# Attention's output bias: its parts made by ScalarE and GpSimd instead of VectorE, first maxima ahead of k's remainders, bias and idle products placed in PE's waits

## The chip, the cores and the metric

One core of one Trainium2 chip runs the whole program. The time is device microseconds of one execution; before and after are each run several times, and the medians are compared. Engines: PE (TensorE), DVE (VectorE), ACT (ScalarE), POOL (GpSimd), and SP (SyncE), which here only issues transfers.

## The reference, cut to what matters

```python
def attention(query, key, value):                 # 16 sequences of 128 rows, 256 wide, 16 heads of 16
    Q, K, V = query @ Wq + bq, key @ Wk + bk, value @ Wv + bv
    attn = softmax(einsum('bhqd,bhkd->bhqk', Q, K) / 4)
    return einsum('bhqk,bhkd->bhqd', attn, V) @ Wo + bo

x = x + tanh(g_xattn) * attention(layernorm(x), ctx, ctx)
x = x + tanh(g_ffn) * moe(layernorm(x))           # router, top 33 rows per expert, 8 experts, scatter-add
```

All of it is float32. The bias of v is added once, with the output bias: since each row of the softmax sums to 1, the kernel uses bv @ Wo + bo.

## The kernel before, in words

Each engine has its own program, written out by hand in the order in which it runs; the engines meet at named semaphores only (`wait_ge`, `then_inc`). There is no scheduler: what stands ahead in an engine's program runs first, and an instruction that waits holds all behind it on its engine.

Float32 products are made from parts. A number is split into a high part (rounded to fp32r or bf16) and the remainder, and products are summed over pairs of parts. ACT usually makes the high part by a copy (`high_*`), DVE the remainder (`rest_*`, `low_*`), POOL the last part.

Stage A projects q, k and v for pairs of sequences (8 pairs, two per round, PE's L1428 to L1432), adds the biases, splits the results in three (`rest_qk`, `rest_v` on DVE, `middle_qk`, `middle_v` on ACT, the lowest part on POOL at L625) and stores q's and k's parts in DRAM. SP loads them again as stacks (`qst`, `kst`, L364), one per batch (= sequence).

Stage B takes the 16 batches one step each, in rounds of four. For batch b: `scores` (PE L1505) makes q by k in four groups of four heads, `maxima` (DVE L1088) reduces each group to row maxima, `turn_maxima` (PE L1533) transposes the maxima of the batch, `row_max` (ACT L794) and `low_max` (DVE L1142) make two parts of them in `mrow`; `scores_t` (PE L1543, L1544) makes the transposed scores less the maxima, `weights` (ACT L815) takes the exponential, `high_weights` (ACT L823) and POOL (L639) make its two parts `p_hi`, `p_lo`, `values` (PE L1563, L1564) multiplies with v. Later steps normalise, transpose and project the output (`project_o`, which first adds the output bias by a product of `half_row` with `bo_parts`), add the residual, and make the router's logits. A group of scores takes the place of the group two before, so PE waits for the maxima (`max_done`); four groups of exponentials fill the ring `p32`.

The change is where stage A ends and stage B begins. In the last half round of stage A, PE already makes batch 0's scores, and DVE takes their maxima among the last remainders (L1088 among L1070 and L1079). Behind stage A, PE turns batch 0's maxima, makes bv @ Wo (L1617), and goes on with batch 1's scores. DVE subtracts the router's row means (L1197 to L1199), makes mrow's low part, takes two maxima of batch 1, adds bo to the product (`bo_all`, L1205), and makes `bo_parts`: 128 rows, the upper 64 with the rounded bias (L1206), the lower 64 with the remainder (L1207); `half_row` holds 2/128 everywhere, so that a product over the 128 rows gives their sum. Then `step_b` begins with batch 1's last two maxima. ACT loads its table for tanh and exp in between (L845) and rounds Wo (L713).

`idle_products` (L1477) are products whose results nothing reads, 512 or fewer columns each; the kernel has them at its start and around the router's sort, where PE would have nothing to do.

Of the kernel before, what the change touches and what calls it, by code (L numbers as in the profile page):

```python
# [128 lines left out]
def build(nc, x, ctx, g_x, g_f, Wq, bq, Wk, bk, Wv, bv, Wo, bo, router, w1, b1, w2, b2, out):  # L129
# [5 lines left out]
    def sem(name):  # L135
        sems[name] = es.enter_context(nc.semaphore(name))
        return sems[name]
# [25 lines left out]
    bias_t = keep("bias_t", [P, 3 * KD], F32)  # L163
    bv_wide = keep("bv_wide", [P, KD, P], F32)
    bo_all = keep("bo_all", [P, D], F32)
    bo_parts = keep("bo_parts", [P, D], F32R)
    half_row = keep("half_row", [P, P], F32R)
    gates = keep("gates", [P, 2], F32)
# [137 lines left out]
    bv_ready, bv_done = sem("bv_ready"), sem("bv_done")  # L306
    eps_ready, gates_ready, const_tr, const_ready = (sem(n) for n in ("eps_ready", "gates_ready", "const_tr", "const_ready"))
    w_hi_ready, bo_ready, head_ready = (sem(n) for n in ("w_hi_ready", "bo_ready", "head_ready"))
    wq_lo_ready, wk_lo_ready, wv_lo_ready, wo_lo_ready = (sem(n) for n in ("wq_lo_ready", "wk_lo_ready", "wv_lo_ready", "wo_lo_ready"))
    dve_step, pool_step = sem("dve_step"), sem("pool_step")  # L310

# [43 lines left out]
    def f32(ap):  # L355
        return ap.bitcast(F32)
# [212 lines left out]
    def _(pool):  # L569
# [63 lines left out]
        def stage_b(i):  # L633
            for u in range(4):
                b, r = 4 * i + u, u % 2
                for g in range(NG):
                    pool.wait_ge(phi_ready, NG * b + g + 1)
                    heads = slice(GH * g, GH * g + GH)
                    pool.tensor_tensor(p_lo[r][:, heads, :], p32[:, g], p_hi[r][:, heads, :],  # L639
                                       ALU.subtract).then_inc(plo_ready, 1)  # L640

        rounds(pool, NB // 4, stage_b)


# [62 lines left out]
    def _(act):  # L707
# [117 lines left out]
        def step_b(i, u):  # L825
            weights(i, u, 0)
            high_o(*shift(i, u, -3))
            x2t_out(*shift(i, u, -4), 4, D)
            high_weights(i, u, 0)
            weights(i, u, 1)  # L830
            high_weights(i, u, 1)
            weights(i, u, 2)
            row_max(*shift(i, u, 1))
            high_weights(i, u, 2)
            weights(i, u, 3)
            high_weights(i, u, 3)

        def stage_b(i):
            for u in range(4):
                step_b(i, u)  # L840

        row_max(0, 0)
        middle_v(NP // 2 - 1, 1)
# [171 lines left out]
    def _(dve):  # L1015
        step = Steps(dve, dve_step)
        dve.memset(eps[:], EPS).then_inc(eps_ready, 1)
        dve.wait_ge(ident_ready, 1)
        dve.tensor_copy(ident_b[:], ident[:])
        dve.tensor_scalar(half_row[:], ident[:], 0.0, 2.0 / P, ALU.mult, ALU.add)  # L1020
# [61 lines left out]
        def maxima(i, u, g):  # L1082
            b = 4 * i + u
            if within(b, NB):
                if g == 0:
                    need(dve, mt_done, b - 1)
                dve.wait_ge(s_done, NG * b + g + 1)
                dve.tensor_reduce(mneg[u % 2][:, GH * g:GH * g + GH], ps[:, 5 + g % 2, :].rearrange("p (h t) -> p h t", h=GH),  # L1088
                                  AX, ALU.max, negate=True).then_inc(max_done, 1)
# [24 lines left out]
        def stage_a(i):  # L1114
            last = is_known(i) and i == NP // 2 - 1
            for r in range(2):
                if not last:
                    means_in(r, stats_in(i + 1, r))
                if not (last and r):
                    low_in(i + r, 1 - r, 1)  # L1120
                    low_in(i + r, 1 - r, 0)
                if not last:
                    norm_in(i + 1, r, roots_in(i + 1, r))
                if last and r:
                    maxima(0, 0, 0)
                    maxima(0, 0, 1)
                rest_qk(i, r, 0)
                if last and r:
                    maxima(0, 0, 2)
                rest_qk(i, r, 1)  # L1130
                if last and r:
                    maxima(0, 0, 3)
                rest_v(i, r)

        step.rounds(NP // 2, stage_a, 4, tail=1)
# [57 lines left out]
            for b in range(first, last):  # L1193
                dve.bn_aggr(mean_var2[:, b, :], stats2[:, b, :]).then_inc(ln2_stats, 1)

        dve.wait_ge(small_landed, 16 * 6)
        step.then_wait(dve.tensor_reduce(router_mean[:, 0:1], router_rows[:], AX, ALU.add))  # L1197
        step.then_wait(dve.tensor_scalar(router_mean[:, 1:2], router_mean[:, 0:1], 1.0 / D, None, ALU.mult))
        dve.tensor_scalar(router_rows[:], router_rows[:], router_mean[:, 1:2], None, ALU.subtract).then_inc(router_ready, 1)  # L1199
        low_max(0, 0)  # L1200
        maxima(0, 1, 0)
        maxima(0, 1, 1)

        dve.wait_ge(bv_done, 1)
        step.then_wait(dve.tensor_tensor(bo_all[:], ps[:, 7, D:2 * D], bo_all[:], ALU.add))  # L1205
        step.then_wait(dve.tensor_copy(bo_parts[:], bo_all[:]))  # L1206
        dve.tensor_tensor(bo_parts[P // 2:, :], bo_all[P // 2:, :], f32(bo_parts[P // 2:, :]), ALU.subtract).then_inc(bo_ready, 1)  # L1207

        def step_b(i, u):
            further, ahead, back, before, out_, routed = (shift(i, u, k) for k in (2, 1, -1, -2, -3, -4))  # L1210
# [212 lines left out]
    def _(pe):  # L1423
# [184 lines left out]

        scores(0, 0, 2)
        scores(0, 0, 3)  # L1610
        turn_maxima(0, 0)

        pe.wait_ge(bias_ready, 1)
        pe.wait_ge(bv_ready, 1)
# [1 line left out]
        for k in range(KD):  # L1616
            ins = pe.matmul(ps[:, 7, D:2 * D], bv_wide[:, k, :], wraw[:, 3, k, :], start=(k == 0), stop=(k == KD - 1))  # L1617
        ins.then_inc(bv_done, 1)
        scores(0, 1, 0)
        scores(0, 1, 1)  # L1620
        pe.wait_ge(head_ready, 1)
# [225 lines left out]
```

## Time and profile before

| | |
|---|---|
| runs of the kernel, us | 405.58, 409.21, 407.96; median 407.96 |
| the profiled execution, us | 409.09, its span 407.3 |
| granted clock, mean over the span | 0.977 |
| busy: PE, DVE, ACT, POOL | 93%, 74%, 64%, 45% of the span |
| stage A, about 9 to 57 us | PE projects without a pause but one around 18 |
| stage B, about 59 to 166 us | 16 batches |
| router, sort and gather, about 166 to 188 us | |
| experts, about 188 to 381 us | PE busy throughout |
| scatter and output, to the end | |

The time of a run is some 1.8 us longer than the span that the profile shows. In the rows further down, times are microseconds from the span's start, and a row of a timeline gives start, length, engine, line, operation, what it writes and reads, and in brackets how long the engine sat idle before it and what ended that. The granted clock is 1.00 at 2.4 GHz and 0.50 at 1.2 GHz.

### The profile page before, as it was taken

Reading aid. Unit: us, or ns where it says so; the run is one execution under the profiler, and the core shown is the slowest. Engines: PE = TensorE matmul, PEld = TensorE weight load, DVE = VectorE, ACT = ScalarE, POOL = GpSimd, SP = SyncE. Lnnn points to the kernel's source line nnn. Section 1 sums busy time; section 2 is a strip of 40 time slices with the busy share of each in tenths; the row PEclk is TensorE's granted clock in tenths of the full one; section 3 lists DMA queues with packets and bytes.
Section 4 is the critical chain, followed back from the end, with each engine's and each line's share of the span. In section 5 each row is a group of like instructions: output and inputs, shape, how many; then the busy total and the mean of one; then the engine's idle time right before and its main releaser. Section 6 shows DMA issues by size and latency. Waiting matters only on the chain.

```text
span 407.3 us, 10993 instructions
## 1 busy us (share of the span) xinstructions
PE 379.3 (93%) x3788; PEld 362.2 (89%) x3788; DVE 302.6 (74%) x689; ACT 259.4 (64%) x478; POOL 182.2 (45%) x164
## 2 busy tenths in 40 slices
PE   5899978999999998779899999999999999999996
PEld 4799977888988887459899999999999999999896
DVE  5699977899889888687937649293764829389586
ACT  4488977888888889998515445251544525152595
POOL 1456676877877877668350311305040130500044
PEclk9989995899999999999999999999999999999999
DMA  7647899666757580102058531404132140300023
GB/s 220 210 143 226 257 263 260 159 165 186 193 161 203 148 287 28 41 6 103 4 171 171 183 103 38 168 0 147 59 103 103 44 162 0 103 2 1 6 87 118
DMA packets 44101, 51.21 MB, mean 126 GB/s; under 512 B 3655, under 2 KB 37925, under 8 KB 44069
## 3 DMA queue, kind: packets, MB, share of 16 engines
q1 hardware_dynamic: 42980, 49.74, 41.8%
q10 hardware_dynamic: 1088, 1.05, 0.9%
q8 instruction: 19, 0.31, 0.4%
q14 instruction: 14, 0.11, 0.1%
HBM read 36.95 MB, written 8.45 MB: 111 GB/s over the span
## 4 chain that ended last, share of the span: by engine, by line
PE 73%; DVE 12%; ACT 7%; issue 4%; DMA 2%; POOL 1%; DVEq 0%; SPq 0%; ACTq 0%; POOLq 0%
PE ps L1428 19%; PE ps L1432 18%; PE ps L1430 18%; DVE mneg L1088 5%; PE ps L1505 3%; PE ps L1707 2%; PE ps L1791 2%; PE ps L1447 2%; PE ps L1543 1%; PE ps L1544 1%; PE ps L1697 1%; ACT x2n L862 1%; PE ps L1606 1%; DVE o L1166 1%; ACT p L815 1%
## 5 line engine op out<-in xcount | busy, mean ns | idle before, releaser
L666 POOL TENSOR_TENSOR w_lo<-w1raw,w_hi 128x2048 fp32r<-128x2048 f32 x7 | 36.6, 5229 | 119.4 <-ACT w_hi L896 119.4
L639 POOL TENSOR_TENSOR p_lo<-p,p_hi 128x512 f16<-128x512 f32 x64 | 74.3, 1167 | 22.3 <-ACT p_hi L823 21.8
L958 ACT ACTIVATE h<-ps,const_t 128x528 f32<-128x528 f32 x64 | 44.8, 700 | 39.0 <-PE ps L1432 35.2
L1428 PE MATMUL ps<-xs_hi,w_hi 128*128 128x264 f32 x256 | 52.5, 284 | 1.5 <-ACT h L958 1.2
L1428 PE MATMUL ps<-h_hi,w_hi 128*128 128x264 f32 x256 | 52.9, 288 | 0.0
L1432 PE MATMUL ps<-xs_hi,w_lo 128*128 128x264 f32 x256 | 52.6, 284 | 0.0
L1430 PE MATMUL ps<-xs_lo,w_hi 128*128 128x264 f32 x256 | 52.5, 284 | 0.0
L1430 PE MATMUL ps<-h_lo,w_hi 128*128 128x264 f32 x256 | 52.2, 285 | 0.0
L1432 PE MATMUL ps<-h_hi,w_lo 128*128 128x264 f32 x256 | 52.1, 285 | 0.0
L901 ACT ACTIVATE w_hi<-w2raw 128x2048 fp32r<-128x2048 f32 x7 | 13.4, 1920 | 58.4 <-PE ps L1432 58.4
L1396 DVE TENSOR_SCALAR xsel<-ps,const_t 128x528 f32 (+1 forms) x16 | 12.3, 768 | 48.1 <-PE ps L1432 48.0
L1377 DVE TENSOR_TENSOR h_lo<-h,h_hi 128x528 fp32r<-128x528 f32 x64 | 46.3, 723 | 2.2
L1088 DVE TENSOR_REDUCE mneg<-ps 128x4 f32<-128x512 f32 x64 | 43.4, 684 | 4.9 <-PE ps L1505 4.1
L815 ACT ACTIVATE p<-ps 128x512 f32<-128x512 f32 x64 | 37.8, 591 | 7.4 <-PE ps L1544 7.1
L1428 PEld LDWEIGHTS ps<-xs_hi,w_hi 128*128 128x128 f32 x256 | 39.8, 188 | 2.2 <-issue 1.7
L823 ACT ACTIVATE p_hi<-p 128x512 f16<-128x512 f32 x64 | 40.2, 629 | 1.1
L1432 PEld LDWEIGHTS ps<-xs_hi,w_lo 128*128 128x128 f32 x256 | 39.9, 188 | 0.0
L1428 PEld LDWEIGHTS ps<-h_hi,w_hi 128*128 128x128 f32 x256 | 39.8, 189 | 0.0
L1430 PEld LDWEIGHTS ps<-xs_lo,w_hi 128*128 128x128 f32 x256 | 39.7, 188 | 0.0
L1430 PEld LDWEIGHTS ps<-h_lo,w_hi 128*128 128x128 f32 x256 | 39.7, 188 | 0.0
L1432 PEld LDWEIGHTS ps<-h_hi,w_lo 128*128 128x128 f32 x256 | 39.7, 188 | 0.0
L1376 DVE CAST h_hi<-h 128x528 fp32r<-128x528 f32 x64 | 28.8, 451 | 14.5 <-ACT h L958 13.8
(205 smaller groups left out, 1040.8 us busy)
## 6 DMA issues: line engine op xcount, KB each, us to landing
w1raw<-in_L_ffn_w_dram SPq DMA_DIRECT2D x8, 1024.0 KB, 5.0
w2raw<-in_L_ffn_w_dram SPq DMA_DIRECT2D x8, 1024.0 KB, 5.1
vring<-vparts SPq DMA_DIRECT2D x8, 400.0 KB, 3.4
qk_scratch<-qparts SPq DMA_DIRECT2D x16, 192.0 KB, 2.4
qk_scratch<-kparts SPq DMA_DIRECT2D x16, 192.0 KB, 2.5
qst<-qk_scratch SPq DMA_DIRECT2D x16, 192.0 KB, 3.0
kst<-qk_scratch SPq DMA_DIRECT2D x16, 192.0 KB, 3.5
hot_t<-rank_rows SPq DMA_DIRECT2D x8, 264.0 KB
```

Of the source, the lines that this page charges most:

```text
L639: pool.tensor_tensor(p_lo[r][:, heads, :], p32[:, g], p_hi[r][:, heads, :], ALU.subtract).then_inc(plo_ready, 1)
L666: pool.tensor_tensor(w1_lo[:], w1raw[:], f32(w1_hi[:]), ALU.subtract).then_inc(w1lo_ready, W1_PIECES)
L815: act.activation(p32[:, g].rearrange("p h t -> p (h t)"), ps[:, g % 2, :], ACT.Exp, scale=float(DK) ** -0.5).then_inc(exp_done, 1)
L823: act.activation(p_hi[r][:, GH * g:GH * g + GH, :], p32[:, g], ACT.Copy).then_inc(phi_ready, 1)
L901: act.activation(w2_hi[:], w2raw[:], ACT.Copy).then_inc(w2hi_ready, 2)
L958: act.activation(h32[m % 2][:], ps[:, 2 * (m % 2):2 * (m % 2) + 2, 0:HALF], ACT.Gelu, bias=b1_col(e, m)).then_inc(gelu_done, 1)
L1088: dve.tensor_reduce(mneg[u % 2][:, GH * g:GH * g + GH], ps[:, 5 + g % 2, :].rearrange("p (h t) -> p h t", h=GH), AX, ALU.max, negate=True) ...
L1376: step.then_wait(dve.tensor_copy(h_hi[:, m], h32[m % 2][:]))
L1377: dve.tensor_tensor(h_lo[:, m], h32[m % 2][:], f32(h_hi[:, m]), ALU.subtract).then_inc(hlo_ready, 1)
L1428: pe.matmul(outs[j], hi, rhs_hi[j], start=first, stop=False)
L1430: pe.matmul(outs[j], hi, rhs_lo[j], start=False, stop=False)
L1432: ins = pe.matmul(outs[j], lo, rhs_hi[j], start=False, stop=last)
```

## The change

Five edits. (1) `bo_parts` is no longer made by DVE. DVE only adds the bias (`bo_sum`); ACT, behind batch 0's step, copies `bo_all` with a scale per row that is 0 for the upper 64 rows and 1 for the lower 64 (`low_rows`, two memsets of DVE at the start); POOL, behind batch 1's low parts, subtracts that copy from `bo_all`. So the upper rows now hold the rounded bias as before, and the lower rows the remainder. (2) In stage A's last half round DVE takes the fourth maximum ahead of k's remainder. (3) DVE makes mrow's low part and two maxima ahead of the router operations, which now stand behind the bias sum. (4) PE makes bv @ Wo ahead of the turn of batch 0's maxima instead of behind it. (5) PE has two idle products of 512 columns ahead of that turn and two behind it.

```diff
--- before.py
+++ after.py
@@ -163,6 +163,7 @@
     bias_t = keep("bias_t", [P, 3 * KD], F32)
     bv_wide = keep("bv_wide", [P, KD, P], F32)
     bo_all = keep("bo_all", [P, D], F32)
+    low_rows = keep("low_rows", [P, 1], F32)
     bo_parts = keep("bo_parts", [P, D], F32R)
     half_row = keep("half_row", [P, P], F32R)
     gates = keep("gates", [P, 2], F32)
@@ -306,6 +307,7 @@
     bv_ready, bv_done = sem("bv_ready"), sem("bv_done")
     eps_ready, gates_ready, const_tr, const_ready = (sem(n) for n in ("eps_ready", "gates_ready", "const_tr", "const_ready"))
     w_hi_ready, bo_ready, head_ready = (sem(n) for n in ("w_hi_ready", "bo_ready", "head_ready"))
+    bo_sum, bo_high, rows_ready = sem("bo_sum"), sem("bo_high"), sem("rows_ready")
     wq_lo_ready, wk_lo_ready, wv_lo_ready, wo_lo_ready = (sem(n) for n in ("wq_lo_ready", "wk_lo_ready", "wv_lo_ready", "wo_lo_ready"))
     dve_step, pool_step = sem("dve_step"), sem("pool_step")
 
@@ -638,6 +640,9 @@
                     heads = slice(GH * g, GH * g + GH)
                     pool.tensor_tensor(p_lo[r][:, heads, :], p32[:, g], p_hi[r][:, heads, :],
                                        ALU.subtract).then_inc(plo_ready, 1)
+                if is_known(b) and b == 1:
+                    pool.wait_ge(bo_high, 1)
+                    pool.tensor_tensor(bo_parts[:], bo_all[:], f32(bo_parts[:]), ALU.subtract).then_inc(bo_ready, 1)
 
         rounds(pool, NB // 4, stage_b)
 
@@ -838,6 +843,10 @@
         def stage_b(i):
             for u in range(4):
                 step_b(i, u)
+                if is_known(i) and i == 0 and u == 0:
+                    act.wait_ge(bo_sum, 1)
+                    act.wait_ge(rows_ready, 1)
+                    act.activation(bo_parts[:], bo_all[:], ACT.Copy, scale=low_rows[:, 0:1]).then_inc(bo_high, 1)
 
         row_max(0, 0)
         middle_v(NP // 2 - 1, 1)
@@ -1015,6 +1024,8 @@
     def _(dve):
         step = Steps(dve, dve_step)
         dve.memset(eps[:], EPS).then_inc(eps_ready, 1)
+        step.then_wait(dve.memset(low_rows[:], 0.0))
+        dve.memset(low_rows[P // 2:, :], 1.0).then_inc(rows_ready, 1)
         dve.wait_ge(ident_ready, 1)
         dve.tensor_copy(ident_b[:], ident[:])
         dve.tensor_scalar(half_row[:], ident[:], 0.0, 2.0 / P, ALU.mult, ALU.add)
@@ -1127,9 +1138,8 @@
                 rest_qk(i, r, 0)
                 if last and r:
                     maxima(0, 0, 2)
+                    maxima(0, 0, 3)
                 rest_qk(i, r, 1)
-                if last and r:
-                    maxima(0, 0, 3)
                 rest_v(i, r)
 
         step.rounds(NP // 2, stage_a, 4, tail=1)
@@ -1193,18 +1203,16 @@
             for b in range(first, last):
                 dve.bn_aggr(mean_var2[:, b, :], stats2[:, b, :]).then_inc(ln2_stats, 1)
 
+        low_max(0, 0)
+        maxima(0, 1, 0)
+        maxima(0, 1, 1)
+
+        dve.wait_ge(bv_done, 1)
         dve.wait_ge(small_landed, 16 * 6)
+        dve.tensor_tensor(bo_all[:], ps[:, 7, D:2 * D], bo_all[:], ALU.add).then_inc(bo_sum, 1)
         step.then_wait(dve.tensor_reduce(router_mean[:, 0:1], router_rows[:], AX, ALU.add))
         step.then_wait(dve.tensor_scalar(router_mean[:, 1:2], router_mean[:, 0:1], 1.0 / D, None, ALU.mult))
         dve.tensor_scalar(router_rows[:], router_rows[:], router_mean[:, 1:2], None, ALU.subtract).then_inc(router_ready, 1)
-        low_max(0, 0)
-        maxima(0, 1, 0)
-        maxima(0, 1, 1)
-
-        dve.wait_ge(bv_done, 1)
-        step.then_wait(dve.tensor_tensor(bo_all[:], ps[:, 7, D:2 * D], bo_all[:], ALU.add))
-        step.then_wait(dve.tensor_copy(bo_parts[:], bo_all[:]))
-        dve.tensor_tensor(bo_parts[P // 2:, :], bo_all[P // 2:, :], f32(bo_parts[P // 2:, :]), ALU.subtract).then_inc(bo_ready, 1)
 
         def step_b(i, u):
             further, ahead, back, before, out_, routed = (shift(i, u, k) for k in (2, 1, -1, -2, -3, -4))
@@ -1608,7 +1616,6 @@
 
         scores(0, 0, 2)
         scores(0, 0, 3)
-        turn_maxima(0, 0)
 
         pe.wait_ge(bias_ready, 1)
         pe.wait_ge(bv_ready, 1)
@@ -1616,6 +1623,9 @@
         for k in range(KD):
             ins = pe.matmul(ps[:, 7, D:2 * D], bv_wide[:, k, :], wraw[:, 3, k, :], start=(k == 0), stop=(k == KD - 1))
         ins.then_inc(bv_done, 1)
+        idle_products(2, 0, 4 * P)
+        turn_maxima(0, 0)
+        idle_products(2, 1, 4 * P)
         scores(0, 1, 0)
         scores(0, 1, 1)
         pe.wait_ge(head_ready, 1)
```

What this makes of DVE's program from the end of stage A to the start of stage B's first step. `mneg` are the maxima (one row with x2 is two groups), `krest` and `vrest` the remainders of k and v, `mrow` the maxima's low part. Before:

```order
L1070 SCALAR_TENSOR_TENSOR krest_108<-ps,bias_t,kparts_114 128x256
L1088 TENSOR_REDUCE mneg_162<-ps 128x4 [waits s_done]
L1079 TENSOR_TENSOR vrest_110<-ps,vparts 128x512 [waits v_lo,v_hi]
L1197 TENSOR_REDUCE router_mean<-router_rows 8x1 [waits small_landed]
L1198 TENSOR_SCALAR router_mean<-router_mean 8x1 [waits dve_step]
L1199 TENSOR_SCALAR router_rows<-router_rows,router_mean 8x256 [waits dve_step]
L1142 TENSOR_TENSOR mrow_164<-ps,mrow_164 16x128 [waits mhi_ready]
L1088 TENSOR_REDUCE mneg_163<-ps 128x4 [waits s_done] x2
L1205 TENSOR_TENSOR bo_all<-ps,bo_all 128x256 [waits bv_done]
L1206 CAST bo_parts<-bo_all 128x256 [waits dve_step]
L1207 TENSOR_TENSOR bo_parts<-bo_all,bo_parts 64x256 [waits dve_step]
L1088 TENSOR_REDUCE mneg_163<-ps 128x4 [waits s_done] x2
```

Now, from the third and fourth maxima of batch 0 on:

```order
L1099 TENSOR_REDUCE mneg_163<-ps 128x4 [waits s_done] x2
L1081 SCALAR_TENSOR_TENSOR krest_109<-ps,bias_t,kparts_115 128x256 [waits k_lo,k_hi]
L1081 SCALAR_TENSOR_TENSOR krest_109<-ps,bias_t,kparts_115 128x256
L1090 TENSOR_TENSOR vrest_111<-ps,vparts 128x512 [waits v_lo,v_hi]
L1152 TENSOR_TENSOR mrow_165<-ps,mrow_165 16x128 [waits mhi_ready]
L1099 TENSOR_REDUCE mneg_164<-ps 128x4 [waits s_done] x2
L1212 TENSOR_TENSOR bo_all<-ps,bo_all 128x256 [waits small_landed,bv_done]
L1213 TENSOR_REDUCE router_mean<-router_rows 8x1
L1214 TENSOR_SCALAR router_mean<-router_mean 8x1 [waits dve_step]
L1215 TENSOR_SCALAR router_rows<-router_rows,router_mean 8x256 [waits dve_step]
L1099 TENSOR_REDUCE mneg_164<-ps 128x4 [waits s_done] x2
```

The fourth maximum moved ahead of the two krest rows, the router's three rows from ahead of mrow to behind the bias sum, and the two bo_parts rows are gone.

PE's program at the same place: `wraw,bv_wide` is bv @ Wo, `ident,mneg` the turn of the maxima, `head_row,ident_b` idle products, `qst` and `kst` rows with `kst` first are scores. Before, from batch 0's third group of scores on:

```order
L1505 MATMUL ps<-kst_153,qst_149 128x128 [waits max_done]
L1505 MATMUL ps<-kst_153,qst_149 128x128 x3
L1505 MATMUL ps<-kst_153,qst_149 128x128 [waits max_done]
L1505 MATMUL ps<-kst_153,qst_149 128x128 x3
L1533 MATMUL ps<-ident,mneg_162 16x128 [waits max_done]
L1617 MATMUL ps<-wraw,bv_wide 128x256 [waits w_landed3,bv_ready,bias_ready]
L1617 MATMUL ps<-wraw,bv_wide 128x256
L1505 MATMUL ps<-kst_154,qst_150 128x128 [waits max_done,stack_landed1]
L1505 MATMUL ps<-kst_154,qst_150 128x128 x3
L1505 MATMUL ps<-kst_154,qst_150 128x128 [waits mrow_ready,max_done]
L1505 MATMUL ps<-kst_154,qst_150 128x128 x3
L1543 MATMUL ps<-qst_149,kst_153 128x128 [waits mrow_ready,head_ready]
```

Now, from its fourth group on:

```order
L1513 MATMUL ps<-kst_154,qst_150 128x128 [waits max_done]
L1513 MATMUL ps<-kst_154,qst_150 128x128 x3
L1624 MATMUL ps<-wraw,bv_wide 128x256 [waits w_landed3,bv_ready,bias_ready]
L1624 MATMUL ps<-wraw,bv_wide 128x256
L1485 MATMUL ps<-head_row,ident_b 128x512 x2
L1541 MATMUL ps<-ident,mneg_163 16x128 [waits max_done]
L1485 MATMUL ps<-head_row,ident_b 128x512 x2
L1513 MATMUL ps<-kst_155,qst_151 128x128 [waits max_done,stack_landed1]
L1513 MATMUL ps<-kst_155,qst_151 128x128 x3
L1513 MATMUL ps<-kst_155,qst_151 128x128 [waits mrow_ready,max_done]
L1513 MATMUL ps<-kst_155,qst_151 128x128 x3
L1551 MATMUL ps<-qst_150,kst_154 128x128 [waits mrow_ready,head_ready]
```

The bias products changed places with the turn, and the turn stands between two pairs of idle products.

ACT's program from the third group's high part of batch 0 to batch 1's first exponential. Before:

```order
L823 ACTIVATE p_hi_158<-p_157 128x512 [waits exp_done]
L815 ACTIVATE p_157<-ps 128x512 [waits st_done]
L823 ACTIVATE p_hi_158<-p_157 128x512 [waits exp_done]
L815 ACTIVATE p_157<-ps 128x512 [waits plo_ready,st_done]
L823 ACTIVATE p_hi_159<-p_157 128x512 [waits exp_done]
```

Now:

```order
L828 ACTIVATE p_hi_159<-p_158 128x512 [waits exp_done]
L820 ACTIVATE p_158<-ps 128x512 [waits st_done]
L828 ACTIVATE p_hi_159<-p_158 128x512 [waits exp_done]
L849 ACTIVATE bo_parts<-bo_all,low_rows 128x256 [waits rows_ready,bo_sum]
L820 ACTIVATE p_158<-ps 128x512 [waits plo_ready,st_done]
L828 ACTIVATE p_hi_160<-p_158 128x512 [waits exp_done]
```

The copy of the bias stands between the two batches. On POOL the subtraction stands likewise behind the second four `p_lo` and ahead of the third.

## Rows read from the trace of the kernel before

**Rows 1.** The chain that ended last, 57 to 67 us (start, us, what).

```profile
57.77 0.87 DVE krest L1070 x2
...
59.23 0.60 DVE vrest L1079
...
60.36 0.34 DVE router_rows L1199
...
60.73 0.29 DVE mrow L1142
...
62.83 1.21 DVE bo_parts L1206
...
64.06 1.34 DVE bo_parts L1207
...
65.43 1.30 DVE mneg L1088 x2
...
66.87 0.37 PE ps L1533
```

**Rows 2.** PE's timeline, around the first turn and around the router's sort.

```profile
59.38 0.27 PE L1533 MATMUL ps<-ident,mneg 128*16 128x128 f32 x1 [2.03 <-DVE mneg L1088]
59.53 1.10 PE L1617 MATMUL ps<-wraw,bv_wide 128*128 128x256 f32 x4
...
168.84 1.02 PE L1477 MATMUL ps<-head_row,ident_b 128*128 128x512 bf16 x4
171.29 0.33 PE L1683 MATMUL ps<-ident,score 128*128 128x128 f32 x1 [1.43 <-DVE score L1281]
```

**Rows 3.** Stretches: length, busy us of PE, PEld, DVE, ACT, POOL; clock; DMA.

```profile
18.00:20.00 2.00, 1.20 (x8) 0.89 (x8) 1.96 (x6) 1.82 (x5) 0.00 (x0) 0.93 0.31 104
...
58.00:60.00 2.00, 0.62 (x3) 0.56 (x4) 2.00 (x5) 0.98 (x4) 1.78 (x2) 1.00 1.05 334
60.00:62.00 2.00, 1.75 (x16) 1.39 (x16) 1.82 (x6) 1.97 (x4) 1.68 (x2) 0.67 1.01 197
...
74.00:76.00 2.00, 1.98 (x39) 1.73 (x37) 1.58 (x4) 1.97 (x5) 1.78 (x2) 0.91 0.16 27
...
170.00:172.00 2.00, 0.70 (x4) 0.45 (x5) 1.14 (x5) 2.00 (x7) 0.75 (x2) 1.00 0.00 0
```

**Rows 4.** ACT's timeline: two row maxima, and the first exponential of batches 0 to 3.

```profile
59.69 0.27 ACT L794 ACTIVATE mrow<-ps 16x128 bf16<-16x128 f32 x1 [0.39 <-PE ps L1533]
...
62.63 0.60 ACT L815 ACTIVATE p<-ps 128x512 f32<-128x512 f32 x1
...
67.28 0.27 ACT L794 ACTIVATE mrow<-ps 16x128 bf16<-16x128 f32 x1 [1.20 <-PE ps L1533]
...
70.39 0.60 ACT L815 ACTIVATE p<-ps 128x512 f32<-128x512 f32 x1 [0.57 <-PE ps L1544]
...
76.23 0.60 ACT L815 ACTIVATE p<-ps 128x512 f32<-128x512 f32 x1
...
81.02 0.60 ACT L815 ACTIVATE p<-ps 128x512 f32<-128x512 f32 x1
```

**Rows 5.** SP's queue: k's last store, batch 3's k stack; below, that stack's landing.

```profile
61.78 1.23 SPq L470 DMA_DIRECT2D qk_scratch<-kparts  x2
...
65.26 1.35 SPq L364 DMA_DIRECT2D kst<-qk_scratch  x3
...
DMA to landing us min/median/max: 3.6/3.6/4.8
```

**Rows 6.** POOL's timeline: k's last part, and Wo's low part.

```profile
59.38 1.16 POOL L625 TENSOR_TENSOR kparts<-krest,kparts 128x512 bf16<-128x512 f32 x1
...
62.61 1.27 POOL L586 TENSOR_TENSOR w_lo<-wraw,w_hi 128x512 fp32r<-128x512 f32 x1 [0.89 <-ACT w_hi L713]
```

**Rows 7.** Lines L866 (ACT) and L653 (POOL): count, duration min/median/max, first and last start.

```profile
L866 ACT ACTIVATE tok_hi<-x2n x16: 399/401/433, 165.7 to 184.5; 128x256 fp32r<-128x256 f32 x16
...
L653 POOL TENSOR_TENSOR tok_lo<-x2n,tok_hi x16: 724/730/743, 166.1 to 185.0; 128x256 fp32r<-128x256 f32 x16
```

More of the change, by code:

```diff
@@ L1194, in row_means @@
                 dve.bn_aggr(mean_var2[:, b, :], stats2[:, b, :]).then_inc(ln2_stats, 1)
[L1196 to L1199, printed above, removed]
         low_max(0, 0)
@@ L1204, in _ @@
         dve.wait_ge(bv_done, 1)
-        step.then_wait(dve.tensor_tensor(bo_all[:], ps[:, 7, D:2 * D], bo_all[:], ALU.add))
-        step.then_wait(dve.tensor_copy(bo_parts[:], bo_all[:]))
-        dve.tensor_tensor(bo_parts[P // 2:, :], bo_all[P // 2:, :], f32(bo_parts[P // 2:, :]), ALU.subtract).then_inc(bo_ready, 1)
+        dve.wait_ge(small_landed, 16 * 6)
+        dve.tensor_tensor(bo_all[:], ps[:, 7, D:2 * D], bo_all[:], ALU.add).then_inc(bo_sum, 1)
+        step.then_wait(dve.tensor_reduce(router_mean[:, 0:1], router_rows[:], AX, ALU.add))
+        step.then_wait(dve.tensor_scalar(router_mean[:, 1:2], router_mean[:, 0:1], 1.0 / D, None, ALU.mult))
+        dve.tensor_scalar(router_rows[:], router_rows[:], router_mean[:, 1:2], None, ALU.subtract).then_inc(router_ready, 1)
         def step_b(i, u):
```

## The prediction

> **What bounds the kernel now.** I read the chain of waits first, between 57 and 67 us, where the projections (stage A) end and the attention loop (stage B) begins. There the chain runs through VectorE almost alone [rows 1]: krest, a maximum, vrest, three router operations, mrow, two maxima, the sum of the output bias, its two parts, two more maxima, and only then PE's turn of the second batch's maxima at 66.87. The two bias parts take 62.83 to 65.43, 2.60 us, in the middle of it (bo_parts twice). Second, PE's timeline [rows 2]: it sat idle for 2.03 us ahead of the first turn of maxima at 59.38, and the bias products come only behind that turn. Third, the stretches with the granted clock [rows 3]: PE was busy for 0.62 of the 2 us from 58 to 60, and the clock, 1.00 until then, averages 0.67 from 60 to 62; it is back at 0.91 in 74 to 76. In between it was at the lower of its two levels, 1.2 GHz. If the mean of each stretch is a mix of 1.0 and 0.5, it fell at about 60.7 and rose at about 74.4, nearly 14 us. Fourth, ScalarE's timeline [rows 4], because every batch of stage B shows there as four exponentials: batch 0 starts at 62.63, batch 1 at 70.39, batch 2 at 76.23, batch 3 at 81.02. So batch 0 took 7.76 us, batch 1 5.84 and batch 2, with the clock back, 4.79. The reader is to see two losses: a wait of ScalarE (1.20 us at 67.28, for PE, which waited for VectorE), and a batch that is slow because PE is.
>
> **The change, part by part.** All of it lies between 57 and 74 us; nothing behind it gets other work, and the loads there wait for steps, not for times.
>
> Maxima ahead of krest. The fourth maximum of batch 0 takes krest's place at 57.77 and ends 0.69 later, 58.45, so PE turns the maxima at about 58.6 instead of 59.38. Krest comes one maximum (0.60) later, vrest keeps its time since the order of two operations is only swapped [rows 1]. Behind krest hang ScalarE's middle part of k and, right behind it on its queue, mrow. Before mrow ScalarE waited 0.39 for PE [rows 4]; now it waits for krest: 59.69 - 0.39 + 0.60 = 59.9, done at 60.2. So this edit alone gains nothing for mrow (0.2 lost); and ScalarE's work behind it, up to the first exponential, moves by 0.0 to 0.2, and I take 62.8 for that exponential. The store of k's parts waits for krest too, through GpSimd, whose part of k starts at 59.38 now [rows 6]; 0.6 more ends it at about 61.1, and SyncE issues that store at 61.78 anyway [rows 5]. That edit costs the loads nothing.
>
> Router operations behind the bias sum. They stood ahead of mrow's low half, from vrest's 59.23 + 0.60 to 60.73, 0.90 us [rows 1]. That half now starts when ScalarE's mrow is done, 60.2: 0.5 earlier. The 0.90 comes back two maxima later.
>
> Bias parts off VectorE: 2.60 less ahead of the last two maxima. The turn of batch 1's maxima so moves by -0.5 + 0.9 - 2.6 = -2.2, from 66.87 to 64.7. Bounds: -2.6 if the router operations find a gap, -1.1 if one of them is held for 1.1 us (below).
>
> ScalarE's copy. It reads 128x256 with a scale per row. Copies of that size to fp32r take 0.40 [rows 7]; at most I allow the 0.60 of an exponential twice as wide [rows 4]; I take 0.40, the nearest in size. It stands between batch 0 and batch 1 on the engine that sets the pace there, so it counts in full. Its input is ready at about 62, five microseconds ahead.
>
> GpSimd's subtraction. Like the 128x256 subtractions that take 0.73 [rows 7], it stands behind batch 1's low parts and ahead of batch 2's. Nothing waits for its result until the first output projection, in batch 3. It delays batch 2's low parts by up to 0.73; the values' products of batch 2 stand a batch behind, so I count zero, and 0.73 at worst.
>
> Bias and idle products on PE. The two bias products moved into the wait (1.10 us by their row) and four idle products at about 0.25 each [rows 2] fill most of 57.2 to 59.3. Two stand between the turn and batch 1's first scores, 0.5 us; those scores are wanted at 60.5, so they are covered. VectorE's two added memsets stand at the very start, where it waits for GpSimd's identity; I count 0 (0.1 at worst).
>
> The sum: with the clock kept, batch 0 and batch 1 go at ScalarE's pace, 4.79 each, as batch 2 did. Batch 1 starts at 62.8 + 4.79 + 0.40 = 68.0 (70.39 now: 2.4 gained), batch 2 at 72.8 if nothing else holds it (76.23 now: 3.4 gained). What is late next is a transfer: batch 3's k stack is issued at 65.26 and the 1.35 behind it and lands 3.6 to 4.8 later [rows 5], so at 70 to 71. PE needs it ahead of batch 1's last scores, which ScalarE wants at 68.0 + 3 x 1.2 = 71.6; scores and products take it 0.7, so 71.7: 0.1 lost. That store and load hang on stage A and don't move, so they cap the gain: batch 2 can't start before some 72, 4.2 earlier. I take **3.3 us**. The profiled execution took 409.09 (span 407.3, 1.8 around it), 1.1 above the median of the runs, 407.96. The sum gives 405.8 against its own execution and 404.7 against the median. I don't know how long the low clock lasted in the others, so I put 0.3 of the gain aside: **405.0**.
>
> A rule that speaks against the change: the bias parts took 1.21 and 1.34 while GpSimd worked from 62.61 to 63.88 [rows 1, 6]. The Trainium skill (SBUF — State Buffer, "Who interferes with whom") says that VectorE in its two-port modes, or with two SBUF inputs, and GpSimd lock each other out for a whole instruction. By it the moved router subtraction, due at 62.5 to 62.9, could stand until 63.9 behind GpSimd's weight part; at 60.36 it took only 0.34 although GpSimd's kparts ran until 60.54 [rows 1, 6], so the trace does not bear that out for this operation. By the row the sum stands; by the rule it is the third rival.
>
> **Rivals.** 1. The clock falls all the same, a little later. For it: by the sum above PE still waits in pieces of some 0.8 us: from batch 1's first scores to mrow's low part (60.5), then for the first exponential (done at 62.8 + 0.6 = 63.4), then for the turn at 64.7, and at 18 to 20 the clock began to fall with 1.20 of 2 us busy [rows 3]. Against it: from 170 to 172 PE was busy for 0.70 of 2 us, with an idle piece of 1.43, and kept 1.00 [rows 2, 3]. Then PE runs the same products at the same low clock as now, but from 2.2 earlier; and since the clock comes back no earlier than now, up to half of that 2.2 is lost again. Gain 1.1 to 2.2, 406.3.
> 2. The change doesn't carry through: the gain stays in batches 0 and 1 and is lost to GpSimd's added subtraction (0.7) and a late stack (up to 0.7 if it lands at 71 and ScalarE runs earlier than I think). Gain about 1.9, 406.1.
> 3. The router subtraction is held by GpSimd until 63.9: 1.1 on VectorE. The turn comes at 65.8 instead of 64.7; ScalarE wants it at 62.8 + 2.4 + 0.5 = 65.7, so only 0.1 to 0.4 is lost: 405.3.
> 4. Slower: the clock falls later still, once batch 2 has begun, when output products have joined and PE is the engine with the most work. A stretch as long as now, 14 us, in which PE bounds every batch costs half of it, 7; less the 3.3 won before, it is 3.7 slower, 411.6. It decides from the point where more than half of that stretch falls behind batch 2's start. For it: 14 us is what the clock needed last time. Against: at 74 to 76 it rose while PE was busy without a pause, and nothing in this change opens a gap there.
>
> **How the numbers follow.** Forecast (clock kept, 3.3 less the caution) 0.52; rival 1 0.27; rival 2 0.10; rival 3 0.06; rival 4 0.05. About 1% (4.1 us, 403.9 and 412.0) is what a measurement of this kernel can tell from no change. The forecast lies 1.1 short of it; three in ten of its own cases pass it (the cap of 4.2, and runs of before that spread from 405.58 to 409.21), 0.16; with the little that the others add, faster 0.20. Rival 4 reaches 412 in under half its cases, and some drift of the chip is left: slower 0.04. Within 1%: 0.76. The range reaches down to the cap and some spread below it (407.96 - 4.2 = 403.8, and 1 for the spread: 402.8) and up to rival 1's smallest gain with the same spread (406.9 + 0.9 = 407.8).
>
> **What would show it.** Right: the granted clock stays at 1.00 from 56 to 76 us; PE's first turn of maxima at about 58.6 and second at about 64.7; ScalarE's row maximum of batch 1 without its wait of 1.20; batch 1 starting at 68.0, batch 2 near 72.9; no VectorE operation over 1 us there. Wrong: a clock of 0.50 anywhere between 60 and 76 (rival 1); batch 2's start moved by 3 but batch 4's by less than 2 (rival 2); the router subtraction taking 1 us or more (rival 3); a low clock behind 76 (rival 4). If batch 1 starts before 67.5, ScalarE was not the pace and the sum is too small.

## The result, and the profile after

The changed kernel took 405.42 us (median of 9 runs, 403.75 to 407.36), the kernel before 407.96 beside it; the ratio is 0.9942, with 0.9914 to 0.9971 as its interval. The prediction was 405.0. The profiled execution took 404.55, its span is 402.8 and its mean clock 0.994 (before 409.09, 407.3 and 0.977).

Not all of the 4.5 us between the two spans belongs to the change. Stage A began differently: its first projections of before follow each other at 0.21 us, those of after at 0.12, and by the third maximum of batch 0, ahead of the instructions moved at that place, after is 1.23 early (55.93 against 57.16). 0.21 is also their spacing in before at 20 to 22, where the granted clock is 0.50, and 0.12 that in after from 24 on, at 1.00; but the clock's column reads 1.00 near 10 us in both, so that the clock makes this difference is not shown. Nor is it the change: the experiments below have executions of both kinds from both kernels (run 2, built on the kernel before, has the third maximum at 55.80; run 4, built on the change, at 57.23). PE's timeline of before, near 10 us:

```profile
10.37 0.41 PE L1432 MATMUL ps<-xt_hi,w_lo 128*128 128x256 f32 x1
10.58 0.41 PE L1428 MATMUL ps<-xt_hi,w_hi 128*128 128x256 f32 x1
```

and of after:

```profile
9.76 0.28 PE L1438 MATMUL ps<-xt_lo,w_hi 128*128 128x256 f32 x1
9.88 0.28 PE L1440 MATMUL ps<-xt_hi,w_lo 128*128 128x256 f32 x1
```

So from here on a "net" change is taken from that third maximum: for after, the difference of the starts plus 1.23. "In before's time" is a start moved by that difference of its own execution, plus 1.23 for after. ScalarE's timeline of after (answers to [rows 4]):

```profile
61.29 0.58 ACT L820 ACTIVATE p<-ps 128x512 f32<-128x512 f32 x1
...
64.05 0.25 ACT L799 ACTIVATE mrow<-ps 16x128 bf16<-16x128 f32 x1
...
65.96 0.49 ACT L849 ACTIVATE bo_parts<-bo_all,low_rows 128x256 fp32r<-128x256 f32 x1
66.36 0.58 ACT L820 ACTIVATE p<-ps 128x512 f32<-128x512 f32 x1
...
70.40 0.60 ACT L820 ACTIVATE p<-ps 128x512 f32<-128x512 f32 x1 [0.50 <-PE ps L1552]
...
71.56 0.58 ACT L820 ACTIVATE p<-ps 128x512 f32<-128x512 f32 x1
...
76.69 0.58 ACT L820 ACTIVATE p<-ps 128x512 f32<-128x512 f32 x1
```

The row maximum of batch 1 (64.05) has lost its wait of 1.20. The first exponentials of batches 0 to 3 are net 0.11, 2.80, 3.44 and 3.10 earlier; the last batch's (149.8 against 154.12) 3.09, the end of the span 3.3. The gain is there by batch 2, gives back 0.3 in batch 3 and then stays. VectorE's timeline of after (answers to [rows 1]):

```profile
57.14 0.86 DVE L1081 SCALAR_TENSOR_TENSOR krest<-ps,bias_t,kparts 128x256 f32<-128x256 f32 x2
...
58.85 0.28 DVE L1152 TENSOR_TENSOR mrow<-ps,mrow 16x128 bf16<-16x128 f32 x1 [0.26 <-ACT mrow L799]
...
60.37 0.41 DVE L1212 TENSOR_TENSOR bo_all<-ps,bo_all 128x256 f32<-128x256 f32 x1
...
61.31 0.34 DVE L1215 TENSOR_SCALAR router_rows<-router_rows,router_mean 8x256 f32<-8x256 f32 x1
61.58 1.27 DVE L1099 TENSOR_REDUCE mneg<-ps 128x4 f32<-128x512 f32 x2
```

No step over a microsecond stands between bias sum and maxima any more. PE's timeline of after (answers to [rows 2]; in brackets the idle time and who ended it):

```profile
56.23 0.81 PE L1624 MATMUL ps<-wraw,bv_wide 128*128 128x256 f32 x3
56.87 0.59 PE L1485 MATMUL ps<-head_row,ident_b 128*128 128x512 bf16 x2
57.36 0.27 PE L1541 MATMUL ps<-ident,mneg 128*16 128x128 f32 x1
...
59.28 0.38 PE L1513 MATMUL ps<-kst,qst 96*128 96x128 bf16 x4 [0.99 <-DVE mrow L1152]
...
63.00 0.27 PE L1541 MATMUL ps<-ident,mneg 128*16 128x128 f32 x1 [0.44 <-DVE mneg L1099]
...
63.90 0.40 PE L1513 MATMUL ps<-kst,qst 96*128 96x128 bf16 x4 [0.63 <-DMA kst<-qk_scratch]
...
69.50 0.40 PE L1513 MATMUL ps<-kst,qst 96*128 96x128 bf16 x4 [1.53 <-DMA kst<-qk_scratch]
```

The wait of 2.03 ahead of the first turn is filled, and in before's time the turns come at 58.59 and 64.23 (57.36 and 63.00 plus 1.23). New are PE's two waits for a k stack; the one of 1.53 is batch 3's. And in stage B the granted clock stays at 1.00 (between 18 and 24, in stage A, both kernels have a low stretch), through pieces in which PE was busy for about half of the time or less (length; busy us of PE, PEld, DVE, ACT, POOL; clock; DMA; answers to [rows 3]):

```profile
58.00:60.00 2.00, 1.01 (x18) 0.86 (x17) 1.71 (x5) 1.95 (x4) 1.30 (x3) 1.00 1.03 233
60.00:62.00 2.00, 1.29 (x21) 0.95 (x19) 1.93 (x6) 1.96 (x5) 1.54 (x2) 1.00 1.01 218
...
68.00:70.00 2.00, 0.50 (x9) 0.50 (x10) 1.23 (x3) 1.87 (x5) 2.00 (x3) 1.00 1.06 249
...
74.00:76.00 2.00, 1.43 (x34) 1.38 (x34) 1.90 (x5) 1.58 (x4) 2.00 (x3) 1.00 0.90 197
```

The chain of waits of after shows what bounds batch 2 now: the store of k's parts and the load of the stack behind it:

```profile
61.24 3.35 DMA qk_scratch<-kparts
...
65.10 4.35 DMA kst<-qk_scratch
69.50 0.41 PE ps L1513 x4
```

### The profile page after: what moved, and what is told of

It reads as the page before. It is cut to its first block, busy times and chain, and to the rows that moved or that the text cites. A ratio compares the mean times of both kernels' runs of the same rounds, so it can differ in the third digit from the quotient of the medians.

```text
span 402.8 us, 11005 instructions
## 1 busy us (share of the span) xinstructions
PE 373.8 (93%) x3792; PEld 356.3 (88%) x3792; DVE 301.1 (75%) x689; ACT 259.1 (64%) x479; POOL 182.5 (45%) x165
## 4 chain that ended last, share of the span: by engine, by line
PE 70%; DVE 11%; ACT 7%; issue 5%; DMA 3%; SPq 2%; POOL 1%; DVEq 0%; ACTq 0%
PE ps L1436 19%; PE ps L1440 18%; PE ps L1438 18%; DVE mneg L1099 5%; PE ps L1513 2%; PE ps L1801 2%; PE ps L1717 2%; PE ps L1455 1%; PE ps L1707 1%; ACT x2n L871 1%; DMA kst<-qk_scratch 1%; DVE o L1176 1%; PE ps L1614 1%; PE ps L1595 1%; DMA qk_scratch<-kparts 1%
```

## The experiments

Twelve runs on three chips, each timed in 12 executions (one in 10) beside the kernel before, whose medians were 407.82, 407.92 and 407.82. "Net" is the change of the first exponential of batch 1 and of the last batch, in the one profiled execution. "Kept" counts executions whose mean clock over the span was 0.99 or more; of before's 103 that were 10, of the changed kernel's 21 (6 of 9 above, 4 of 12 in run 5) 10. It is a rough sign of stage B: a low stretch in stage A or in the router's sort lowers the mean too, and run 3's profiled execution counts with its 0.992 although it was at 0.50 from 65.9 to 69.4.

| kernel | median us | ratio and interval | net, batch 1 / last | kept |
|---|---|---|---|---|
| 1 the change, PE's order of before | 405.72 | 0.9953 (0.9928 to 0.9977) | -2.03 / -2.05 | 3 of 12 |
| 2 PE's edits only | 408.24 | 1.0008 (0.9986 to 1.003) | -0.54 / -0.12 | 0 of 12 |
| 3 bias parts on VectorE, new order | 406.01 | 0.9954 (0.9925 to 0.9984) | -2.58 / -2.85 | 3 of 12 |
| 4 maxima and router as before | 404.97 | 0.9937 (0.9914 to 0.9959) | -2.97 / -1.61 | 5 of 10 |
| 5 the change again | 406.55 | 0.9958 (0.9922 to 0.9993) | -2.37 / -1.90 | 4 of 12 |
| 6 no idle products | 406.08 | 0.9948 (0.9923 to 0.9973) | -2.21 / -1.88 | 1 of 12 |
| 7 ring load later | 407.44 | 0.9973 (0.9941 to 1.0004) | -2.37 / -1.70 | 1 of 12 |
| 8 eight more idle products | 406.26 | 0.9955 (0.9926 to 0.9984) | -2.85 / -2.77 | 8 of 12 |
| 9 before, only Wo's low part later | 406.01 | 0.9969 (0.9941 to 0.9997) | -1.68 / -1.43 | 3 of 12 |
| 10 bias parts behind the router | 408.29 | 1.0028 (0.9995 to 1.006) | -0.47 / -0.11 | 0 of 12 |
| 11 router's waits filled | 406.28 | 0.9979 (0.9951 to 1.0007) | -1.89 / -1.41 | 7 of 12 |
| 12 both waits filled | 406.16 | 0.9976 (0.9946 to 1.0006) | -2.70 / -3.11 | 8 of 12 |

**First, which half carries the gain.** Theory 1 is the prediction's: VectorE's shorter chain and the kept clock each give a part. Theory 2: the clock is the whole gain. Theory 3: VectorE's chain is, and PE's edits give nothing.

*1. The change with PE's old order.*

```diff
+        turn_maxima(0, 0)
         pe.wait_ge(bias_ready, 1)
...
-        idle_products(2, 0, 4 * P)
-        turn_maxima(0, 0)
-        idle_products(2, 1, 4 * P)
```

> The change without its two edits on PE: the bias products stand behind the first turn again and there are no idle products; the edits on VectorE, ScalarE and GpSimd stay. Theory 1 (both halves count: VectorE's shorter path and the kept clock): PE idles for about 1.2 us ahead of the first turn, the granted clock falls at about 60 to 66 in most executions, batch 1 starts about 2 earlier than in the kernel before, the median lies at 406.0 to 406.8, 1.1 to 2.0 under before. Theory 2 (the clock is the whole gain): 407.5 to 408.5, no better than before. Theory 3 (VectorE's path is the whole gain): 405.0 to 405.8, as the changed kernel, also where the clock falls.

405.72, and the clock fell at 63.28 until 70.1. Theory 2 falls. Theory 1's number was a little too high, Theory 3's is close: most of the gain in the median needs no edit of PE.

*2. Before with PE's edits* (that diff with the signs turned, on the kernel before).

> The kernel before with the two edits on PE alone (bias products ahead of the first turn, four idle products around it). Theory 1: VectorE still makes the bias parts, so the second turn stays at 66 to 67 and ScalarE's row maximum of batch 1 still waits for about 1; only batch 1 runs at the higher clock. Gain 1.0 to 1.5, median 406.4 to 407.0. Theory 2: 405.0 to 405.8. Theory 3: 407.5 to 408.5.

No gain, and the clock kept in no execution. Theory 1's gain for this half missed; Theory 3's number came. In its profile VectorE's two parts stand as long as ever, and the turn behind them waits 3.08 us. VectorE, then GpSimd beside it:

```profile
61.33 1.34 DVE L1206 CAST bo_parts<-bo_all 128x256 fp32r<-128x256 f32 x1
62.70 1.26 DVE L1207 TENSOR_TENSOR bo_parts<-bo_all,bo_parts 64x256 fp32r<-64x256 f32 x1
```

```profile
61.24 1.27 POOL L586 TENSOR_TENSOR w_lo<-wraw,w_hi 128x512 fp32r<-128x512 f32 x1 [0.89 <-ACT w_hi L713]
62.47 2.50 POOL L639 TENSOR_TENSOR p_lo<-p,p_hi 128x512 f16<-128x512 f32 x2
```

*3. The new order, but the parts still made by VectorE* (no copy on ScalarE, no subtraction on GpSimd).

```diff
-        dve.tensor_tensor(bo_all[:], ps[:, 7, D:2 * D], bo_all[:], ALU.add).then_inc(bo_sum, 1)
+        step.then_wait(dve.tensor_tensor(bo_all[:], ps[:, 7, D:2 * D], bo_all[:], ALU.add))
+        step.then_wait(dve.tensor_copy(bo_parts[:], bo_all[:]))
+        dve.tensor_tensor(bo_parts[P // 2:, :], bo_all[P // 2:, :], f32(bo_parts[P // 2:, :]), ALU.subtract).then_inc(bo_ready, 1)
```

> The change, but VectorE makes both bias parts itself behind the bias sum, as before (the router operations follow). Theory 1: the two operations take 0.7 to 2.6 us; the second turn comes that much later than in the changed kernel, of which 1.0 is covered by ScalarE's own work and some more by batch 3's late k stack: 0.3 to 1.3 slower than the changed kernel, 405.7 to 406.7. Theory 2: as the changed kernel, 405.0 to 405.8. Theory 3: 407 to 408.

This was the surprise: most of the gain, with the two instructions put back. Theory 3 (407 to 408) falls. Theory 1's range holds, but it had left the two 0.7 to 2.6 us, and they took 0.33 and 0.42. VectorE's timeline of this run, then GpSimd's:

```profile
60.43 0.33 DVE L1206 CAST bo_parts<-bo_all 128x256 fp32r<-128x256 f32 x1
60.80 0.42 DVE L1207 TENSOR_TENSOR bo_parts<-bo_all,bo_parts 64x256 fp32r<-64x256 f32 x1
...
61.87 0.62 DVE L1210 TENSOR_SCALAR router_rows<-router_rows,router_mean 8x256 f32<-8x256 f32 x1
```

```profile
59.47 1.15 POOL L619 TENSOR_TENSOR vparts<-vrest,vparts 128x512 bf16<-128x512 f32 x1
61.07 1.28 POOL L588 TENSOR_TENSOR w_lo<-wraw,w_hi 128x512 fp32r<-128x512 f32 x1 [0.45 <-ACT w_hi L715]
```

About a microsecond earlier than in run 2, the parts fall around GpSimd's gap from 60.62 to 61.07. The router's subtraction, 0.34 elsewhere, now meets w_lo: 0.62, ending (62.49) 0.14 behind w_lo's end (62.35).

*4. Parts off VectorE, but the fourth maximum behind krest and the router ahead of mrow, as before.*

> The change with its two reorderings on VectorE undone: the fourth maximum behind k's remainder again, the router operations ahead of mrow's low part. Theory 1: mrow's low part 0.5 to 0.9 later, all of it inside ScalarE's table load, the second turn 0.1 to 0.5 earlier or the same; nothing moves behind batch 1: 405.0 to 405.8. A rival: the first turn 0.8 later holds everything behind it, 0.8 slower, 406.2.

404.97, as good as the change, so no gain of the two reorderings is seen once the parts are gone. In before's time the first turn is 0.78 later than the change's (59.44 - 0.07 = 59.37 against 58.59), and batch 1 is not; that the fourth maximum ahead of krest gains nothing by itself the prediction had said. Its profiled execution lost the clock from 71.2, still in batch 1, to 74.6, and again around the router's sort; of its net 2.97 at batch 1, 1.61 are left at the last.

**Second, the clock.**

*5. The change again*, on another chip, with profile.

> The changed kernel itself, beside the three below on one chip: 404.8 to 405.8. It is the measure for them.

The median, 406.55, missed the 404.8 to 405.8. The profiled execution lost the clock, from 64.69 to 71.5 and again, in the router's sort, from 167.09 to 173.9:

```profile
64.00:66.00 2.00, 1.94 (x21) 1.65 (x22) 1.45 (x3) 1.89 (x5) 2.00 (x3) 0.67 0.97 282
66.00:68.00 2.00, 2.00 (x21) 2.00 (x20) 1.02 (x4) 1.75 (x4) 1.42 (x2) 0.50 0.93 260
```

Same program, last batch net 1.90 earlier instead of 3.09. That is the prediction's first rival, with the size that it gave (1.1 to 2.2).

*6. Without the four idle products.*

```diff
-        idle_products(2, 0, 4 * P)
         turn_maxima(0, 0)
-        idle_products(2, 1, 4 * P)
```

> The change without its four idle products; the bias products stay ahead of the first turn. Theory 1 (the idle products keep the clock): it falls in stage B in most executions, as without both edits on PE (63.3 to 70.1 there), 0.3 to 1.0 slower than the changed kernel. Rival: the bias products alone fill enough, and the time is that of the changed kernel within 0.3.

406.08, which is not slower than the change on the same chip (406.55 in run 5): Theory 1's price for the idle products is not seen. One execution in 12 kept the clock, against 4. In the profile it was low from 61.5 to 71.7:

```profile
62.00:64.00 2.00, 1.51 (x11) 0.97 (x12) 1.12 (x2) 1.94 (x5) 2.00 (x2) 0.50 1.07 304
```

*7. SyncE issues the load of the values' ring behind batch 2's stacks.*

```diff
-        load_values(0, 0)
         load_stacks(sp, 0, 2)
         store(3, 1)
+        load_values(0, 0)
         load_stacks(sp, 0, 3)
```

> The change with one transfer moved: SyncE issues the first load of v's ring (400 KB, 0.53 us of its queue) behind the last store of q's and k's parts instead of ahead of batch 2's stacks. Theory (in the changed kernel batch 3's k stack, landing at 69.45 with PE 1.53 idle for it, is what is late): stacks 2 and 3 land 0.3 to 1.0 earlier, PE's wait shrinks by as much, batch 2 starts 0.3 to 0.7 earlier and the end follows: 0.3 to 0.7 faster than the changed kernel. Rival: the transfers share one full bandwidth there, so the stack lands when it did, and the ring lands later and holds batch 0's values: 0 to 1 slower.

Batch 2's wait for its stack went. Batch 3's stack was issued hardly earlier: at 65.28, against 65.41 in the change (64.25 + 1.03 and 64.18 + 1.23 from the third maximum's shift); its load waited for the store of k's part in both. The clock fell at 64.74. No gain, 407.44; what this would be worth with the clock kept was not seen.

*8. Eight more idle products*, three behind the first turn (with one more wait of PE ahead of them) and five between the products of batch 0's step.

> The change with eight more idle products in PE's waits of batches 0 and 1 (three ahead of mrow's low part, two ahead of the first exponential, one ahead of and two behind the second turn). Theory 1 (in a third of the changed kernel's executions the clock falls in stage B and costs about 2): those executions go, the median falls by 0.3 to 0.8 and the spread shrinks. Rival: the low clocks of those executions lie elsewhere (at the start and at the router's sort), median and spread as the changed kernel, or 0.2 slower by the products' own time.

The mean clock was now 0.99 or more in 8 of 12 executions, and in stage B of the profile it was kept, yet the median is no better (406.26). Of the executions that kept it, these have a median of 406.2, the change's four on the same chip 404.96. The runs do not settle whether the added products cost that: the profiled execution had its third maximum at 57.25, 1.32 behind that of after and ahead of every added product, and its net at the last batch, 2.77, is only 0.3 less than after's.

**Third, what held the parts.** Theory A, from run 3: the parts are short, and they waited for GpSimd. If so, it is enough to move GpSimd, and it is harmful to move the parts back into w_lo.

*9. The kernel before, and only Wo's low part later on GpSimd.* VectorE and PE are untouched.

```diff
-        low_w(3, wo_lo_ready)
...
                     pool.tensor_tensor(p_lo[r][:, heads, :], p32[:, g], p_hi[r][:, heads, :],
                                        ALU.subtract).then_inc(plo_ready, 1)
+                if is_known(b) and b == 1:
+                    low_w(3, wo_lo_ready)
```

> The kernel before with one line moved: GpSimd makes Wo's low part behind batch 1's low parts instead of ahead of batch 0's. VectorE still makes both bias parts in the old place. Theory A (the 2.6 us of the bias parts are mostly a collision with GpSimd's Wo part; they took 0.33 and 0.42 where GpSimd was free): they take 0.3 to 0.5 each, the second turn of maxima comes 1.5 to 1.8 earlier, batch 1 starts 1.3 to 2.0 earlier, the median falls by 1.0 to 2.0 to 405.8 to 406.9. Theory B (the work itself is the cost): they take 1.2 and 1.3 as before and nothing changes, 407.4 to 408.4.

Theory A holds, with 406.01. VectorE, then GpSimd, which is idle for 2.25 ahead of 64.16:

```profile
63.03 0.29 DVE L1206 CAST bo_parts<-bo_all 128x256 fp32r<-128x256 f32 x1
63.36 0.42 DVE L1207 TENSOR_TENSOR bo_parts<-bo_all,bo_parts 64x256 fp32r<-64x256 f32 x1
```

```profile
64.16 1.15 POOL L637 TENSOR_TENSOR p_lo<-p,p_hi 128x512 f16<-128x512 f32 x1 [2.25 <-ACT p_hi L823]
```

1.43 us net are left at the last batch, in an execution that lost the clock at about 60.9.

*10. Run 3 with the router's operations ahead of the bias sum*, so that the parts fall on w_lo again.

> The kernel with the bias parts on VectorE, but behind the router operations instead of ahead of them, so that they fall on GpSimd's Wo part again. Theory A: they take 1.0 to 1.4 each (against 0.33 and 0.42 in the other order), the second turn comes 1.2 to 2 later than there, the median 0.6 to 1.5 above it, 406.6 to 407.6. Theory B: as in the other order, 405.7 to 406.4.

Theory A holds again, and the time was even higher than it said. Beside a w_lo at 61.24 (1.27) the parts are as long as in before, and the second turn is idle for 3.08:

```profile
61.46 1.19 DVE L1209 CAST bo_parts<-bo_all 128x256 fp32r<-128x256 f32 x1
62.69 1.26 DVE L1210 TENSOR_TENSOR bo_parts<-bo_all,bo_parts 64x256 fp32r<-64x256 f32 x1
```

*11 and 12. More idle products in the router's sort* (4 and 17 become 9 and 22), *and there and in five of run 8's places (three behind the first turn, two in batch 0's step).*

> The changed kernel with five more idle products in each of the router's two waits of PE (1.43 and 1.53 us there; the five take 1.1). Theory: the other low stretch of the clock, at 167 to 174 in several traces, costs about 1.0 and goes; the median falls by 0.3 to 1.0 against the changed kernel, to 404.6 to 405.8. Rival: the clock falls for the idle time ahead of these waits too, no difference.

> The kernel with the router's waits filled and, in stage B, five more idle products (three ahead of mrow's low part, two ahead of the first exponential's end). Theory: the clock is kept in both places in most executions, 404.2 to 405.4, lowest of all. Rival: the added products of stage B cost 0.3 to 1 by themselves (the kernel with eight of them kept the clock in eleven of twelve executions and was no faster), 405.5 to 406.3.

The mean clock was 0.99 or more in 7 and 8 of 12 executions (the expectation's eleven of twelve for run 8 counts from 0.987 on), and the medians are not below the changed kernel's, which was not timed on this chip. In run 11 the profile shows no fall in the sort, but one from 63.81 to 74; in run 12 one at 164.6. No version here beats the changed kernel by more than the intervals.

## Why the prediction came out as it did

**The parts' 2.60 us: the saving was right, the cause wrong.** This is the step that failed. The prediction took 1.21 and 1.34 [rows 1] for VectorE's own work and set aside the rule that could have told otherwise. All but free of GpSimd the two take 0.29 to 0.33 and 0.42 (runs 3 and 9); some 1.8 us was waiting, for w_lo and then for batch 0's low parts. The Trainium skill (SBUF — State Buffer, "Who interferes with whom") has VectorE in its two-port modes, or with two SBUF inputs, and GpSimd lock each other out for a whole instruction. Runs 2, 3, 9 and 10 agree: 1.19 to 1.34 beside GpSimd's work, 0.29 to 0.42 in its gaps. The row used against it, router_rows at 60.36, could not decide: it began 0.18 ahead of the end of kparts (59.38 + 1.16 [rows 6]) and ended 0.16 behind it, just as the held 0.62 of run 3 ended 0.14 behind w_lo. Little was to be seen with so short an overlap.

Because of this the prediction did not see that its edits do the same thing twice. Taking the parts away (run 4), shifting them into GpSimd's gap (run 3) or shifting GpSimd (run 9) each avoids one collision; their ratios, 0.9937, 0.9954 and 0.9969, are not told apart from the change's 0.9942 and 0.9958 by their intervals, and the change, which does the first two at once, gains no more than run 4. Runs 2 and 10, which keep the collision, gain nothing. What run 9's move would add to the change was not run.

**The turns.** In before's time the first came at 58.59 (58.6 predicted), the second at 64.23 (64.7). The half microsecond more is in small terms: mrow's low part came 0.65 earlier instead of 0.5, and batch 1's first two maxima and the bias sum took some 0.25 less.

**Router behind the bias sum.** Rival 3 did not come, but closely: the subtraction began at 61.31, 0.15 ahead of w_lo in GpSimd's timeline, and took 0.34. Run 3 shows it held.

```profile
61.46 1.33 POOL L588 TENSOR_TENSOR w_lo<-wraw,w_hi 128x512 fp32r<-128x512 f32 x1 [0.46 <-ACT w_hi L718]
...
72.85 0.77 POOL L645 TENSOR_TENSOR bo_parts<-bo_all,bo_parts 128x256 fp32r<-128x256 f32 x1
73.58 8.19 POOL L641 TENSOR_TENSOR p_lo<-p,p_hi 128x512 f16<-128x512 f32 x7
```

**ScalarE's copy** took 0.49, not 0.40, and **GpSimd's subtraction** 0.77, not 0.73. Counted as nothing, the latter may be part of the 0.34 given back in batch 3, where GpSimd runs without a pause from 71.73 on; no run took it out alone. Run 3, which has no such subtraction, gives nothing back between batches 2 and 3 (net 2.55 and 2.54), but its clock had fallen before. Rival 2, by which the gain would be lost behind batch 2, did not come: 3.09 are left at the last batch.

**Batches 1 and 2: two sizes were off and cancelled.** In before's time batch 1 began at 67.59 (68.0 predicted) and batch 2 at 72.79 (72.9). Batch 0 began at 62.52 instead of 62.8, and ScalarE was quicker than 4.79 per batch: 66.36 - 61.29 less the copy is 4.58. And the cap by batch 3's stack was mis-sized, 0.50 of ScalarE's time (1.53 of PE's) in place of 0.1. The cap itself was named rightly; the store and load in after's chain are it.

**The clock.** It stayed up in stage B of the profiled execution, and the net gain there, 3.3, is the sum's. That is partly luck: of the three profiled executions whose stage B is the change's program (after, runs 5 and 11), two lost it there, at 64.69 and 63.81, so rival 1, given 0.27, is no rarity, and the size that it named came (net 1.90 and 1.41 at the last batch against 1.1 to 2.2). How often it comes, the mean clocks do not tell, as they cover the whole span: 9 of the changed kernel's 21 are at 0.985 or less. 405.42 is 0.4 above the forecast. Whether the low clock makes up that 0.4 is not shown either: the execution that took 405.42 had a mean of 0.994.

At like mean clock the gain is small: 0.99 and more against the same, 405.41 became 404.49, 0.985 and less against the same, 408.30 became 407.36, 0.9 each. These groups mix chips and places of the low stretch, so this is an estimate. By it the rest of the 2.5 between the medians goes with how many executions keep the clock, 10 of 103 before and 10 of 21 now. The removed collision seems to have a hand in that, none of 12 with PE's edits alone against 10 of 21. For the idle products it is open: 1 of 12 without them against 4 of 12 on the same chip, at a median no lower. What PE's edits add to the median (405.72 in run 1 against 405.42) is inside the uncertainty, and the two were not timed on one chip.

**Rival 4** (a fall once batch 2 has begun, with 3.7 lost) was not seen at that size. The nearest is run 4, whose low stretch began at 71.2 and lasted 3.4 us; 1.4 less of the net is left behind it, of which PE's wait of 1.80 for batch 3's stack, ahead of that stretch, may have a part. The low clocks behind 76 in the profiles (runs 2, 4, 5, 6, 9, 10 and 12) lie in or just ahead of the router's sort.

## What to carry to other kernels

When a row is several times longer than its size explains, look at what ran beside it before pricing it as work, here at GpSimd beside VectorE; moving either instruction out of the other's way gave about as much as taking it off the engine (about a microsecond between runs 10 and 3). A row only speaks against such a lock if it overlapped for longer than its own length. And where the clock falls in some executions only, judge an edit by how often it is kept as well as by one profile.

## What was not expected of the hardware

- The same CAST of 128x256 took 0.29 and 1.34, the same 64x256 subtraction 0.42 and 1.34, by whether a GpSimd instruction was running beside it.
- The same seems to show elsewhere. VectorE's division of the outputs, 128x128 with two inputs in SBUF, took 0.29 to 0.41 in four of its first five executions in before (the fifth 1.29). In after, where GpSimd works almost without a pause there, the first five took 0.67 to 0.96; later ones, up to 150 us, took 0.28 to 0.38 in both. Two of the five:

```profile
72.37 0.67 DVE L1176 TENSOR_TENSOR o<-osum,orec 128x128 f32<-128x128 f32 x1
...
79.78 0.96 DVE L1176 TENSOR_TENSOR o<-osum,orec 128x128 f32<-128x128 f32 x1
```

- How little PE did says little about the clock by itself: after kept 1.00 through 68 to 70 with 0.50 of 2 us busy, run 6 fell at about 61.5 and was at 0.50 from 62 to 64 with 1.51 of 2 busy, after 0.62 of 2 busy from 58 to 60 at 1.00. What decides was not found.
